# A gated cross-attention and expert layer on eight cores: one head's low part moved to VectorE, seven dummy products added, one weight load issued earlier

## What was changed

The low part of the queries of the second head (`stack`, 1) is computed on VectorE and no longer on GpSimd; semaphore counts follow. `FILLS` holds 20 entries that name a slot instead of 13; those up to slot 20 were 0, 1, 2, 4, 7, 13, 16, 20 and are 0, 1, 2, 2, 2, 5, 8, 9, 10, 12, 12, 13, 14, 15, 20. The load of `sup_raw` is issued ahead of the copies of head 6 instead of head 7. Other positions in the list move by a few slots.

```diff
-TAILS = ((0, 2, 1, 3, 8, 10, 5, 8, 12, 14, 16, 17, 20, 21),
-         (2, 0, 2, 0, 6, 7, 4, 9, 10, 12, 16, 19, 29, 32),
-         (1, 3, 2, 5, 13, 15, 5, 6, 11, 17, 19, 26, 33, 35),
-         (0, 0, 0, 2, 9, 12, 0, 5, 9, 16, 17, 21, 22, 22))
+TAILS = ((0, 2, 1, 4, 8, 10, 5, 7, 12, 14, 16, 17, 20, 21),
+         (2, 0, 2, 0, 6, 7, 5, 9, 10, 12, 16, 18, 30, 31),
+         (1, 4, 2, 5, 13, 16, 2, 6, 11, 18, 18, 27, 33, 36),
+         (0, 0, 0, 5, 9, 11, 1, 6, 9, 17, 17, 21, 22, 22))
 VALS_AT = (3, 22, 51, 64)
-STAT_AT = (2, 10, 30)
+STAT_AT = (2, 8, 28)
 PREP_AT = (3, 25, 32)
-STACKS = (53, 1, 2, 6)
+STACKS = (50, 2, 2, 6)
 SMALL = 31
-BIAS = 35
-ZERO = 88
-DERIVE = 90
-SPLITS = (56, 56, 57, 58, 79, 82)
-UP_FILL = (91, 93, 84, 88)
+BIAS = 38
+ZERO = 86
+DERIVE = 91
+SPLITS = (56, 56, 58, 58, 79, 79)
+UP_FILL = (92, 93, 84, 89)
 WARM = 22
-FILLS = (20, 38, 0, 30, 7, 13, 1, 53, 16, 4, 57, 2, 121, 66, 104, 175, 135, 218, 203, 241, 179, 276)
+FILLS = (20, 39, 1, 32, 0, 13, 2, 55, 12, 2, 57, 2, 5, 66, 8, 9, 10, 12, 14, 15, 190, 269)
 ROWS_AT = (4, 4)
 SMALL_LD = 8
-SUP_LD = 7
+SUP_LD = 6
...
-        N_ENGINE = [6] + [2] * (HG - 1)
+        N_ENGINE = [6, 3, 2, 2]
...
-                elif kind == "stack" and piece[1] > 0:
+                elif kind == "stack" and piece[1] > 1:
...
-                    pool.wait_ge(low_rdy, j)
+                    pool.wait_ge(low_rdy, j - 1)
...
+                elif kind == "stack" and piece[1] == 1:
+                    dve.wait_ge(qh_rdy, 1)
+                    v.tensor_tensor(qst[0][HR:2 * HR, 1, :], qn[HR:2 * HR, :], prep[0][HR:2 * HR, QH, :].bitcast(F32),
+                                    ALU.subtract).then_inc(stk0[1], 1)
...
-                        wait(pe, low_rdy, j)
+                        wait(pe, low_rdy, j - 1)
```

More of the change, by code:

```diff
@@ L566, in _ @@
                             act.wait_ge(stk0[0], N_ENGINE[0])
-                            act.wait_ge(low_rdy, HG - 1)
+                            act.wait_ge(stk0[1], N_ENGINE[1])
+                            act.wait_ge(low_rdy, HG - 2)
                         elif g == 3:
```

## The program it belongs to

```python
def attn(q, k, v):                       # q = layernorm(x), k = v = ctx; (b, 256, 512)
    qh = q.reshape(b*8, 32, 512); kh = k.reshape(b*8, 32, 512); vh = v.reshape(b*8, 32, 512)
    qk = einsum('bdm,bdn->bmn', qh, kh) / sqrt(32)
    return einsum('bmn,bcn->bcm', softmax(qk, -1), vh).reshape(b, 256, 512)

def ffn(x):                              # 6 routed experts of 256, shared part of 512
    w = softmax(masked_top6(x @ Wg + bg))[:, :6]
    h = silu(x @ Wgate[n] + bgate[n]) * (x @ Wup[n] + bup[n])
    routed = sum_n w[:, n] * (h @ Wdown[n] + bdown[n])
    return routed + silu(x @ Ws_up + bs_up) @ Ws_down + bs_down

x = x + tanh(g_xattn) * attn(layernorm(x), ctx, ctx)
x = x + tanh(g_ffn) * ffn(layernorm(x))
```

## Where the time went without the edit

| what | before |
|---|---|
| time, median of 3 runs | 229.07 us (228.27 to 229.85) |
| the profiled execution: its own time / span of its slowest core | 227.77 us / 225.9 us |
| spans of the eight cores | 223.9 to 225.9 us |
| mean granted TensorE clock, by core | 0.977 to 0.985 |
| busy: PE / PEld / DVE / ACT / POOL | 216.9 / 150.4 / 110.4 / 114.9 / 141.3 us |
| load of `sup_raw` (1 MB), issue to landing | 6.8 us |

### Its profile

One profiled execution on the slowest core, in us unless ns is written; L12 is line 12 of the kernel. 1 busy time (PEld: TensorE's weight loads), 2 busy tenths in 40 slices (PEclk: granted clock), 3 DMA queues, 4 the chain that ended last, 5 costly groups with the idle time before them and its releaser, 6 DMA issues. The chain is left out here.

```text
span 225.9 us, 3440 instructions; the slowest of 8 cores (223.9 to 225.9 us)
## 1 busy us (share of the span) xinstructions
PE 216.9 (96%) x1202; PEld 150.4 (67%) x1202; DVE 110.4 (49%) x205; ACT 114.9 (51%) x200; POOL 141.3 (63%) x134
## 2 busy tenths in 40 slices
PE   7979999999999999999998999999999999999993
PEld 3346643454563553887786888888888888888882
DVE  3677655685777613542963665124224314304404
ACT  4987887985799993536532433333333333333000
POOL 5488757885769997406568398665665665566110
PEclk9985799999999999999999999999999999999999
DMA  6456483434438006999990000000000000000004
GB/s 120 125 182 177 93 252 64 107 75 108 107 99 259 34 3 154 249 268 344 286 266 19 1 3 0 0 0 0 3 0 0 0 3 0 0 0 1 3 0 186
DMA packets 15577, 20.28 MB, mean 90 GB/s; under 512 B 2684, under 2 KB 8856, under 8 KB 15560
## 3 DMA queue, kind: packets, MB, share of 16 engines
q1 hardware_dynamic: 15560, 20.06, 32.1%
HBM read 13.68 MB, written 1.05 MB: 65 GB/s over the span
## 5 line engine op out<-in xcount | busy, mean ns | idle before, releaser
L710 DVE TENSOR_REDUCE negmax<-ps_s 128x1 fp32r<-128x512 f32 x64 | 42.1, 686 | 19.0 <-PE ps_s L881 18.7
L514 POOL TENSOR_TENSOR arena<-probs,arena 128x512 fp32r<-128x512 f32 x30 | 39.2, 1311 | 15.2 <-ACT arena L638 15.2
L638 ACT ACTIVATE arena<-probs 128x512 fp32r<-128x512 f32 x30 | 18.9, 632 | 54.5 <-PE ps_t L823 19.8
L600 ACT ACTIVATE probs<-ps_t 128x512 f32<-128x512 f32 x64 | 36.4, 596 | 11.0 <-PE ps_t L902 10.4
L519 POOL TENSOR_TENSOR arena<-hv,arena 128x512 fp32r<-128x512 f32 x16 | 21.0, 1311 | 25.6 <-DVE arena L808 25.6
L881 PE MATMUL ps_s<-arena 96*128 96x512 f32 x64 | 32.9, 515 | 1.1 <-DVE negmax L710 0.7
L902 PE MATMUL ps_t<-arena 97*128 97x512 f32 x64 | 28.8, 453 | 1.4 <-ACT arena L592 0.9
L492 POOL TENSOR_TENSOR sdn_raw<-probs 128x512 f32<-128x512 f32 x16 | 20.4, 1278 | 7.4 <-ACT probs L600 5.2
L881 PEld LDWEIGHTS ps_s<-arena 96*128 96x128 f32 x64 | 13.4, 209 | 16.6 <-DVE negmax L710 10.7
L821 PE MATMUL ps_t<-xt,arena 128*128 128x512 f32 (+1 forms) x64 | 23.6, 368 | 0.5 <-ACT hv L657 0.5
L821 PE MATMUL ps_s<-xt,arena 128*128 128x512 f32 (+1 forms) x64 | 23.4, 365 | 0.1
(11 more groups left out here) (165 smaller groups left out, 405.7 us busy)
## 6 DMA issues: line engine op xcount, KB each, us to landing
arena<-arena SPq DMA_DIRECT2D x81, 64.0 KB, 2.0
probs<-in_L_ffn_Wgate SPq DMA_DIRECT2D x5, 512.0 KB, 10.2
probs<-in_L_ffn_Wup SPq DMA_DIRECT2D x5, 512.0 KB, 11.2
probs<-in_L_ffn_Wdown SPq DMA_DIRECT2D x5, 512.0 KB, 11.3
xa<-in_x SPq DMA_DIRECT2D x4, 256.0 KB, 4.3
ct<-in_ctx SPq DMA_DIRECT2D x4, 256.0 KB, 4.5
sup_raw<-in_L_ffn_Ws_up SPq DMA_DIRECT2D x1, 1024.0 KB, 6.8
sdn_raw<-in_L_ffn_Ws_down SPq DMA_DIRECT2D x1, 1024.0 KB, 10.9
```

Of the source, the lines that this page charges most:

```text
L514: gp.tensor_tensor(shaped(w_slot(u)[:, 1, :], src), src, shaped(w_slot(u)[:, 0, :], src).bitcast(F32), ALU.subtract).then_inc(wlo_rdy, 1)
L600: nc.scalar.activation(probs[:, g % 2, h % HG, c, :], ps_t[c % 2][:], ACT.Exp).then_inc(t_free, 1)
L638: nc.scalar.activation(shaped(w_slot(u)[:, 0, :], src), src, ACT.Copy).then_inc(whi_rdy, 1)
L710: v.tensor_reduce(negmax[:, h % 2, c:c + 1], ps_s[c % 2][:], axis=AX.X, op=ALU.max, negate=True)\
```

## Expected

TensorE was taken to bound 16 to 24 us at clock 0.50, with GpSimd's 6.52 us the next limit. Terms -1.9 + 0.5 + 0.7 = -0.7 us, about -1 with later placements, gave 228.0 us, range 225.2 to 230.6.

## Measured

Slower: a run takes 0.91% more time than it did.

| what | before | changed |
|---|---|---|
| time, median of 8 runs each | 228.39 us (227.55 to 229.85) | 230.55 us (229.24 to 232.07) |
| ratio, 95% interval | | 1.0091 [1.0051, 1.0131] |
| the profiled execution: its own time / span of its slowest core | 227.77 / 225.9 us | 230.93 / 229.1 us |
| spans of the eight cores | 223.9 to 225.9 us | 225.1 to 229.1 us |

The account below looks back on a forecast made before the run.

Parts of the forecast that it names:

- the sum: Whole kernel, if the clock holds: -1.9 + 0.5 + 0.7 = -0.7 us; with later placements, about -1 us.
- way to slower: Clock falls all the same, dummies run at half speed, VectorE's 0.7 us on top: 230.8 us; slower by over 1%, 0.16.
- I expect them in time: Copies for head 6, behind the 1 MB load that takes 6.8 us to landing: expected in time, no term charged.
- a clock that holds: About ten microseconds of clock fall, including 16 to 24 us: added dummies hold the clock up, winning 1.9 us.
- the dummies: Eight instead of three between slots 7 and 15, three in slot 2: up to 3.2 us of TensorE, charged 0.5 us.
- what is won early stays won: After the early stretch TensorE is again the full engine, so the early gain, 1.9 us, should last.
- The term of 0.7 us for the low part on VectorE: At the start, VectorE is full until 14.90 us, so the piece moved from GpSimd is charged 0.7 us.
- the later placements: Dummies placed later in the kernel: worth a few tenths of a us, bringing the sum to about -1 us.

## Review

### Why the prediction was wrong

It forecast about 1 us faster, 228.0 us; the kernel became 0.9% slower, 230.55 against 228.39 us. That this still lies in the stated range, 225.2 to 230.6 us, is luck: no term of the sum, and not its way to slower either, stands for what cost the time.

**The cause.** The load of `sup_raw`, issued one head earlier, is the whole of the loss. With the load alone moved back, the changed kernel took 227.98 us, 0.9993 [0.9976, 1.0011] of the kernel before; with the load alone moved forward, the kernel before took 231.30 us, 1.0111 [1.0040, 1.0181]. SyncE issues the copies of head 6 (six of 64 KB, its keys and queries) behind the 1 MB. In the changed kernel's trace they land after 4.5 to 6.4 us (medians by core), with the load moved back after 2.0, and TensorE waits 0.28 to 1.60 us for them on five of eight cores. On the slowest core, which waited 1.60 us, the clock then falls to half speed for about 3 us, which costs 1.5 us more: from the first score of head 6 to that of head 8 it needs 11.7 us, a core whose clock stayed at 1.00 needs 10.2 us. The time is that of the slowest core, so one core hit is enough.

**The step that failed.** The prediction said of these copies, with the load ahead of them, "I expect them in time" and gave them no term in the sum. It set no issue and landing times against the score that needs them. The trace of before had the rows for it: copies just ahead of the load landed after 2.0 us, those behind it, of head 7, after 4.9 to 6.8 us (medians by core), and on core 7 TensorE already waited 0.64 us for them. On core 6, where they took 4.9 us, the last copy of head 6 was issued at 25.8 us and the first score of head 6 came at 30.9 us. Behind the load it would be issued some 0.6 us later, with about 4.4 us left, so an estimate from these rows alone has it late.

The Trainium skill, "DMA: Bandwidth & Descriptors", section "Queues, rings and completion order", says that each transfer engine takes the descriptors of one ring in order and, between rings, takes turns packet by packet. The changed trace agrees with the first half: on its slowest core the copies of 64 KB behind the load land after 5.4 us, those just ahead of it after 2.5 us (medians). With the load issued from ScalarE's queue, the turns between rings did not bring the copies in sooner than behind the load in SyncE's queue: on three cores the last copy of head 6, issued within 0.2 us of the load, landed after 7.0 to 8.6 us, and the score waited 1.30 to 3.18 us.

**The clock.** The prediction took 1.9 us for a clock that holds. It did not hold: with the load moved back, all eight traced cores still had their first fall (0.65 to 0.79 over the stretch from 16 to 24 us; before, 0.50 to 0.77). From the first score of head 1 to that of head 4 they needed 11.7 us in the mean, as before, so nothing was won there. The size was near: with the low part back on GpSimd, a core whose clock stayed at 1.00 needed 10.5 us for this stretch, one at 0.68 from 16 to 24 us 12.5 us.

The sum also took the dummies and the low part on VectorE as independent. With the low part on VectorE (the changed kernel, and with its load moved back, its load in ScalarE's queue or its old dummies), none of 280 cores, counted over all executions, had a mean granted clock of 0.997 or more. With it back on GpSimd and the new dummies kept, 32 of 120 did; in the kernel before, 18 of 336. The dummies do shorten the fall: with the old list in the changed kernel 36 of 72 cores had a mean clock of 0.978 or less, with the new list 6 of 64. (Between slots 7 and 15 the old list has two dummies, not three as the prediction counted.)

On one core whose clock did stay at 1.00, with the low part back on GpSimd, ScalarE stood 1.65 us for the copies of the last head until 69.5 us, and TensorE 0.66 us for ScalarE: part of the early gain was given back there. The sum took for granted that what is won early stays won; the copies that SyncE issues one after another are a second path that the faster TensorE runs into.

**VectorE.** The term of 0.7 us for the low part on VectorE was of the right kind and somewhat small: TensorE's wait at the first score of head 1 grew from 0.66 to 1.72 us, and was 0.88 us when the piece was put back, so the piece is 0.84 us of it. But it did not reach the end: with load and low part both back the ratio was 1.0005 [0.9975, 1.0034], with the load alone back 0.9993. Two things are seen in the traces. With the load alone back, the cores come to head 4 later than before by 0.85 us (means over eight cores) but need 17.6 us instead of 18.2 from there to head 8; this fits the later placements, forecast at a few tenths, though no run moved them alone. With both back, cores that come earlier wait longer: three waited 0.62 to 1.21 us for the copies of head 7, with the load alone back one, 0.42 us.

**The way to slower.** The prediction named a clock that falls all the same, with dummies at half speed, for 230.8 us. The size was near, the mechanism was not: with the load back all of that is still in the kernel, and it is not slower. Whether the dummies cost some tenths is open: with the old list, 1.0046 [1.0006, 1.0086] against 1.0091 [1.0051, 1.0131].

The Trainium skill, "TensorE: Matmul & The Clock Gate", section "HAM oscillation — how this bites in real kernels", warns that a wait for DMA between products can drop the clock, so that the wait is paid and then half speed on top. The changed trace agrees on the slowest core: 1.60 us of wait, then half speed that cost 1.5 us; core 7 with 1.17 us kept its clock. The length of the wait alone does not decide it: in the trace with the load in ScalarE's queue a wait of 1.30 us was followed by a clock of 0.50, in that with the old dummies one of 1.84 us was not.

### What to carry to other kernels

A prefetch that nobody needs for 50 us is not free when small copies with a deadline are issued behind it: for every copy, set issue time plus landing time, with the load in front, against the time of the first instruction that waits for it. Read this on all cores and not only on the slowest, since the same load lands at different times on each (after 6.1 to 9.8 us here), and the one that is hit sets the time. And before crediting a gain at the start, look for the second path, here SyncE's chain of copies, at which a faster engine will arrive too early. Two terms that act on the same stretch, here dummies that fill TensorE's waits and a piece that lengthens one of them, are not to be added as if each acted alone.

### What the runs showed of the hardware

- The same 1 MB load, issued at 22.6 to 23.4 us of each core's span, took 6.1 to 9.8 us to land, by core, in one execution of the changed kernel.
- With the load issued from ScalarE's queue, a 64 KB copy from SyncE's queue issued within 0.2 us of it landed after 7.0 to 8.6 us on three cores; the last copies issued 0.2 to 1.1 us ahead of it landed after 2.0 to 3.4 us on the other five.
- The first fall of the clock differs from core to core with the same kernel: with the low part back and the load early, the granted clock from 16 to 24 us was 1.00 on three cores of one execution and 0.63 to 0.84 on the other five.
- In the changed kernel, and with the low part back or the load in ScalarE's queue, cores whose clock fell behind a wait for the copies of head 6 needed 11.7 us from there to head 8, the others 10.2 to 10.6 us. Of waits between 1.30 and 1.84 us some were followed by the fall and some were not.
